# Paired first statistics, placeholder matrix products during the routing, early conversion of the second expert's weights, and a packed conversion code

**Trace summary.** The page is one execution under the profiler, slowest core; times in us unless marked ns, Lnnn a source line. Parts: engine busy times, 40 slices in busy tenths (PEclk is TensorE's granted clock), DMA queues, the critical chain, the costliest instruction groups (busy, mean ns, idle before and its releaser), DMA issues.

```text
span 603.0 us, 16488 instructions
## 1 busy us (share of the span) xinstructions
PE 524.2 (87%) x3930; PEld 434.8 (72%) x3931; DVE 335.0 (56%) x1153; ACT 333.5 (55%) x881; POOL 302.7 (50%) x335
## 2 busy tenths in 40 slices
PE   3788888888888247999999999999999999999981
PEld 2566676666676146888888888878888888888871
DVE  3688888888887782433535343353433443333342
ACT  1799999898897005344655544553634642434341
POOL 6447567566661124534656655454464464324212
PEclk9999999999999659999999999999999999999995
DMA  7731531332111150621446272162352112111112
GB/s 207 214 89 55 159 98 57 96 99 82 58 40 45 37 204 20 228 38 26 166 95 216 46 235 44 18 223 48 93 159 44 18 26 44 21 32 28 25 17 26
DMA packets 40027, 52.40 MB, mean 87 GB/s; under 512 B 5584, under 2 KB 34640, under 8 KB 39984
## 3 DMA queue, kind: packets, MB, share of 16 engines
q1 hardware_dynamic: 32496, 41.50, 21.8%
q0 software_dynamic: 7488, 10.39, 10.2%
HBM read 41.32 MB, written 10.56 MB: 86 GB/s over the span
## 4 chain that ended last, share of the span: by engine, by line
PE 59%; DVE 5%; issue 2%; ACT 0%; DVEq 0%; POOLq 0%; ACTq 0%
PE ps L1283 34%; PE ps L1297 12%; PE ps L1299 6%; PE ps L1341 5%; PE ps L1260 1%; DVE row_hot L977 1%; DVE hT L1068 0%; PE ps L1176 0%; POOLq L49 0%; DVE til_hot L971 0%; ACT y_small L712 0%; DVE upto L947 0%; DVEq L1013 0%; DVE row_f L975 0%; DVE y_out L1024 0%
## 5 line engine op out<-in xcount | busy, mean ns | idle before, releaser
L1283 PE MATMUL ps<-wts,xT 128*128 x896 | 215.2, 396 | 3.4 <-DVE xT L1018 2.3
L1283 PEld LDWEIGHTS ps<-wts,xT 128*128 128x128 f32 x896 | 166.6, 189 | 37.1 <-issue 4.3
L651 ACT ACTIVATE probs<-masked,neg_max 128x192 f32<-128x192 f32 x256 | 112.8, 445 | 6.1 <-DVE neg_max L802 6.1
L1297 PE MATMUL ps<-wts,hT 128*128 x298 | 110.4, 410 | 4.3 <-DVE hT L1068 4.3
L1053 DVE TENSOR_TENSOR hidden<-ps,gated 128x512 f32<-128x512 f32 x78 | 53.0, 689 | 103.8 <-PE ps L1283 63.0
L594 POOL DMA_INDIRECT out_dram<-y_out,add_row x39 | 62.5, 1603 | 89.6 <-DVE y_out L1024 68.6
L542 POOL TENSOR_TENSOR wts<-raw,wts 128x2048 f32 x14 | 64.5, 4606 | 40.7 <-DVE wts L1034 22.4
L1299 PE MATMUL ps<-wts,hT 128*128 x298 | 83.8, 281 | 0.0
L802 DVE CUSTOM_DVE_ANT_0 masked<-ps,mask 128x192 f32<-128x192 f32 x256 | 76.0, 352 | 7.0 <-PE ps L1108 4.3
L736 ACT ACTIVATE gated<-ps 128x512 f32<-128x512 f32 x78 | 46.0, 597 | 54.2 <-PE ps L1283 53.2
L1297 PEld LDWEIGHTS ps<-wts,hT 128*128 128x128 f32 x298 | 56.1, 188 | 17.2 <-issue 5.2
(11 more groups left out here) (159 smaller groups left out, 730.9 us busy)
## 6 DMA issues: line engine op xcount, KB each, us to landing
raw<-in_L_ffn_W_dram SPq DMA_DIRECT2D x24, 1024.0 KB, 5.2
v_in<-in_ctx_dram SPq DMA_DIRECT2D x16, 256.0 KB, 4.2
x_in<-in_x_dram SPq DMA_DIRECT2D x16, 128.0 KB, 2.1
k_in<-in_ctx_dram SPq DMA_DIRECT2D x16, 128.0 KB, 2.2
x_res<-in_x_dram SPq DMA_DIRECT2D x16, 128.0 KB, 2.8
out_dram<-x SPq DMA_DIRECT2D x16, 128.0 KB, 1.8
xn_rows_dram<-xn SPq DMA_DIRECT2D x16, 128.0 KB, 1.7
out_dram<-zero_rows SPq DMA_DIRECT2D x1, 896.0 KB, 6.0
```

The costliest lines, as they stand in the source:

```text
L651: ins = act.activation(probs[g][:, a // 2, :, a % 2, :], masked[g][:, a, :].rearrange("p (j c) -> p j c", j=3), ACT.Exp, scale=-1.0, bias= ...
L1283: ins = pe.matmul(ps_h[:, m, a, :], xT[n][:, x_part, c, :], w[:, part, c, HALF * a:HALF * a + HALF], start=first or not whole, stop=last)
L1297: pe.matmul(ps_out[:, :], hT[n][:, 0, c, :], w[:, c, :, :].rearrange("p a n -> p (a n)"), start=(c == cs[0]), stop=False)
```

**Starting point.**

| what | value |
|---|---|
| time, median of three executions | 600.3 us (600.24 to 602.12) |
| the profiled execution's own time, its span | 604.64 us, 603.0 us |
| mean granted TensorE clock | 0.967 of full speed |
| TensorE products busy | 524.2 us (87% of the span) |
| VectorE, ScalarE, GpSimd busy | 335.0, 333.5, 302.7 us |
| the chain that ended last: PE, DVE, issue | 59%, 5%, 2% |

**Reference program.**

```python
def _L0_xattn_ref(q, k, v, W_proj, b_proj):      # q = layernorm(x), k = v = ctx
    scores = jnp.einsum('bhqd,bhkd->bhqk', qh, kh) * scale
    scores = jnp.where(dist[None, None] > WINDOW, -jnp.inf, scores)
    y = jnp.einsum('bhqk,bhkd->bhqd', jax.nn.softmax(scores, axis=-1), vh)
    return y.transpose(0, 2, 1, 3).reshape(Bsz, Tlen, N_EMBD) @ W_proj.T + b_proj
def _L0_ffn_ref(x, Wg, W1, W3, W2):              # E = 8 experts, TOP_K = 2
    top_v, top_i = jax.lax.top_k(xf @ Wg, TOP_K)
    top_w = jax.nn.softmax(top_v, axis=-1)
    y = silu(xf @ W1[e]) * (xf @ W3[e]) @ W2[e]  # for each expert e, F = 1024
    return sum over the two chosen experts of top_w * y
x = x + _L0_xattn_ref(_layernorm(x), ctx, ctx, W_proj, b_proj)   # x: (8, 256, 256)
x = x + _L0_ffn_ref(_layernorm(x), Wg, W1, W3, W2)
```

**Change tried.**

- Start: the loads of `x` go ahead of those of `ctx`; the statistics of both first tiles are taken one behind the other, in buffers of their own, then both are normalised; the permutation and turning of the projection's weights move from the prologue into steps 1 to 3 of the attention.
- Routing: TensorE runs 4 and 3 placeholder products around the first turns, 8 ahead of the rank products, 36 behind them, 2 between chunks of the slot products, 20 (was 16) behind those.
- ScalarE runs a one-column Silu right behind the routing's Exp.
- The second expert's weights are converted ahead of the tile loop, not in its first tile.
- One packed value (expert times two plus slot; zero for none) stands in for three values loaded per conversion.
- A gather copies its row numbers behind a wait, not ahead of it.

```diff
-WARM_UP = (16, 4)
+WARM_UP = (4, 3, 8, 36, 2, 20, 4)
...
             for m in range(2):
                 load_x(0, m)
+            for m in range(2):
                 load_k(0, m)
...
+                pool.wait_ge(S["xT_lo_done"], times(t - 2))
                 pool.tensor_copy(gather_row[n][:, :], slot_tok[:, bass.ds(t, 1)]).then_inc(S["rows_read"], 1)
                 pool.wait_ge(S["rows_read"], times(t + 1))
-                pool.wait_ge(S["xT_lo_done"], times(t - 2))
...
-                is_first = pool.value_load(tile_tab[0:1, 2, bass.ds(t, 1)], min_val=0, max_val=1)
-                with pool.If(is_first > 0):
-                    expert = pool.value_load(tile_tab[0:1, 0, bass.ds(t, 1)], min_val=0, max_val=E - 2)
-                    to = pool.value_load(tile_tab[0:1, 3, bass.ds(t, 1)], min_val=0, max_val=1)
+                code = pool.value_load(tile_tab[0:1, 2, bass.ds(t, 1)], min_val=0, max_val=2 * E - 1)
+                with pool.If(code > 0):
+                    expert = pool.snap(code // 2, min_val=0, max_val=E - 1)
+                    to = pool.snap(code % 2, min_val=0, max_val=1)
...
-            convert(0, 0)
+            pool.wait_ge(S["w3_lo_done"], times(2))
+            w_lo(1, 1, 0)
             gather(UNROLL, 0)
-            convert(0, 2)
+            w_lo(1, 1, 2)
...
+                if (i, s) == (0, 1):
+                    permute_w()
...
             act.activation(ex[:, :], diff[:, :], ACT.Exp).then_inc(S["ex_done"], 1)
+            act.activation(silu_ready[:, :], diff[:, 0:1], ACT.Silu)
...
+            for n in range(2):
+                act.wait_ge(L[f"x2_out{n}"], landed(N_TILE // 2))
+                act.wait_ge(L[f"xn_out{n}"], landed(N_TILE // 2))
+            for m in range(3):
+                w_hi(1, 1, m)
             act.wait_ge(S["tables_done"], times(1))
...
-            stats1(0, 0)
-            first_normalise(0)
...
-            stats1(0, 1)
-            first_normalise(1)
+            for q in range(2):
+                stats1(0, q)
+            for q in range(2):
+                first_normalise(q)
...
             x_lo(0, 0)
+            dve.wait_ge(S["w_hi_done"], times(5))
+            dve.tensor_tensor(wts[:, 1, 1, MAT // 2:MAT], raw[1][:, :], wts[:, 1, 1, 0:MAT // 2].bitcast(F32), ALU.subtract)\
+                .then_inc(S["w3_lo_done"], 1)
...
             pe.wait_ge(S["consts_done"], times(1))
-            for a in range(4):
+            keep_warm(WARM_UP[0], ident, ident)
+            for a in (0, 2, 1, 3):
                 turn_round(0, a, ps[:, a, 0:D])
-            pe.wait_ge(S["w_perm_done"], times(2))
...
+            keep_warm(WARM_UP[1], ident, ident)
...
+                if (i, s) == (0, 2):
+                    turn_w()
...
+            keep_warm(WARM_UP[2], before, ones)
             pe.wait_ge(S["chosen_done"], times(1))
...
+            keep_warm(WARM_UP[3], before, ones)
...
+                if a % HOT_CHUNK == HOT_CHUNK - 1 and a < N_CHOICE - 1:
+                    keep_warm(WARM_UP[4], before, ones)
...
-            keep_warm(WARM_UP[0])
+            keep_warm(WARM_UP[5], before, ones)
```

More of the change, by code:

```diff
@@ L127, in attention_and_experts @@
         zero_rows = sb("zero_rows", [P, D + E], F32)
[L128 to L131, removed]
+        st1 = [sb(f"st1_{q}", [P, 6], F32) for q in range(2)]
+        mv1 = [sb(f"mv1_{q}", [P, 2], F32) for q in range(2)]
+        ve1 = [sb(f"ve1_{q}", [P, 1], F32) for q in range(2)]
+        rstd1 = [sb(f"rstd1_{q}", [P, 1], F32) for q in range(2)]
         st2 = sb("st2", [P, 6], F32)
@@ L166, in attention_and_experts @@
         gates = table("gates", N_CHOICE)
+        silu_ready = table("silu_ready", 1)
         gates_2nd = table("gates_2nd", N_TILE)
@@ L175, in attention_and_experts @@
         pad_row = table("pad_row", SLOT_COLS)
+        to_convert = table("to_convert", SLOT_COLS)
         tab_f = table("tab_f", 5, SLOT_COLS)
@@ L395, in rstd1_task @@
                 pool.wait_ge(S["ln1_stats"], times(b * 2 + q + 1))
-                pool.tensor_tensor(rstd1[:, :], ve1[:, :], neg_half[:, :], ALU.pow).then_inc(S["rstd1_done"], 1)
+                pool.tensor_tensor(rstd1[q][:, :], ve1[q][:, :], neg_half[:, :], ALU.pow).then_inc(S["rstd1_done"], 1)
             pool.memset(ident[:, :], 0.0).then_inc(S["pool_link"], 1)
@@ L408, in _ @@
                     .then_inc(S["pool_link"], 1)
-            rstd1_task(0, 0)
+            for q in range(2):
+                rstd1_task(0, q)
             pool.wait_ge(S["pool_link"], times(5))
@@ L414, in _ @@
                     .then_inc(S["consts_done"], 1)
-            rstd1_task(0, 1)
             pool.memset(zero_rows[:, :], 0.0).then_inc(S["pool_link"], 1)
@@ L450, in normalise @@
                 pool.wait_ge(S["rstd1_done"], times(b * 2 + q + 1))
-                pool.wait_ge(S["round_done"], times((b - 1) * 4 + 2 * q + 2))
+                pool.wait_ge(S["round_done"], times((b - 1) * 4 + 2 * q + 2 if b > 1 else 4))
                 pool.nop().then_inc(S["pool_waited"], 1)
-                pool.tensor_scalar(q_ln[q][:, :], x_in[q][:, :], mv1[:, 0:1], rstd1[:, 0:1],
+                pool.tensor_scalar(q_ln[q][:, :], x_in[q][:, :], mv1[q][:, 0:1], rstd1[q][:, 0:1],
                                    ALU.subtract, ALU.mult).then_inc(S["q_ln_done"], 1)
@@ L598, in convert @@
             def convert(t, m):
-                is_first = pool.value_load(tile_tab[0:1, 2, bass.ds(t, 1)], min_val=0, max_val=1)
-                with pool.If(is_first > 0):
-                    expert = pool.value_load(tile_tab[0:1, 0, bass.ds(t, 1)], min_val=0, max_val=E - 2)
-                    to = pool.value_load(tile_tab[0:1, 3, bass.ds(t, 1)], min_val=0, max_val=1)
+                code = pool.value_load(tile_tab[0:1, 2, bass.ds(t, 1)], min_val=0, max_val=2 * E - 1)
+                with pool.If(code > 0):
+                    expert = pool.snap(code // 2, min_val=0, max_val=E - 1)
+                    to = pool.snap(code % 2, min_val=0, max_val=1)
                     if m == 2:
-                        pool.wait_ge(S["w3_lo_done"], times(expert + 2))
-                    w_lo(expert + 1, to, m)
+                        pool.wait_ge(S["w3_lo_done"], times(expert + 1))
+                    w_lo(expert, to, m)
             for n in range(UNROLL):
@@ L636, in copy_round @@
             def copy_round(b, m, u, bank=ps_round):
-                act.wait_ge(S["round_done"], times(b * 4 + 2 * m + 1))
+                act.wait_ge(S["round_done"], times(b * 4 + 2 * m + 1 if b > 0 else m + 1))
                 act.activation(kT[u][:, :, P * m:P * m + P], bank.rearrange("p (c t) -> p c t", c=NC), ACT.Copy)\
@@ L671, in _, with permute_w @@
                 copy_round(0, a, 0, ps[:, 2 * a, 0:D])
[L672 to L676, removed]
+            def permute_w():
+                act.wait_ge(L["weights_in"], landed(3))
+                for r in range(2):
+                    src = w_nat[:, :, :].rearrange("p c (a e r d) -> p (c a) e r d", e=2, r=2, d=HD)
+                    dst = w_perm[:, :, :].rearrange("p c (a r e d) -> p (c a) r e d", e=2, r=2, d=HD)
+                    act.activation(dst[:, :, r, :, :], src[:, :, :, r, :], ACT.Copy).then_inc(S["w_perm_done"], 1)
             def step(i, s):
@@ L715, in convert @@
             def convert(t, m):
[L718 to L721, removed]
+                code = act.value_load(tile_tab[0:1, 2, bass.ds(t, 1)], min_val=0, max_val=2 * E - 1)
+                with act.If(code > 0):
+                    expert = act.snap(code // 2, min_val=0, max_val=E - 1)
+                    to = act.snap(code % 2, min_val=0, max_val=1)
                     if m < 2:
@@ L725, in convert @@
                         act.wait_ge(S["out_done"], times(t))
-                    w_hi(expert + 1, to, m)
+                    w_hi(expert, to, m)
+            for n in range(2):
[3 more added lines that the diff above has]
+                w_hi(1, 1, m)
             act.wait_ge(S["tables_done"], times(1))
@@ L766, in stats1 @@
                 dve.wait_ge(L[f"x_in{q}"], landed(b + 1))
-                dve.wait_ge(S["q_ln_done"], times(b * 2 + q))
+                dve.wait_ge(S["q_ln_done"], times(b * 2 + q - 1))
                 n = (b * 2 + q) * 2
-                dve.bn_stats(st1[:, :], x_in[q][:, :]).then_inc(S["ln1_link"], 1)
+                dve.bn_stats(st1[q][:, :], x_in[q][:, :]).then_inc(S["ln1_link"], 1)
                 dve.wait_ge(S["ln1_link"], times(n + 1))
                 dve.nop().then_inc(S["dve_waited"], 1)
-                dve.bn_aggr(mv1[:, :], st1[:, :]).then_inc(S["ln1_link"], 1)
+                dve.bn_aggr(mv1[q][:, :], st1[q][:, :]).then_inc(S["ln1_link"], 1)
                 dve.wait_ge(S["ln1_link"], times(n + 2))
-                dve.tensor_scalar(ve1[:, :], mv1[:, 1:2], EPS, float(HD), ALU.add, ALU.mult)\
+                dve.tensor_scalar(ve1[q][:, :], mv1[q][:, 1:2], EPS, float(HD), ALU.add, ALU.mult)\
                     .then_inc(S["ln1_stats"], 1)
```

(60 more changed lines are left out.)

**Estimate beforehand.** Prologue and attention, VectorE's routing chain and TensorE's tile loop were taken to set the end in sequence. 4.0 - 1.0 + 0.6 + 1.0 + 1.6 = 6.2 us gave 594.1 us, 8 in 10 between 591.0 and 597.5.

**Effect.** Run time went down by 0.67%.

The changed kernel takes 598.16 us (median of 20 runs, 594.59 to 600.75), the kernel before beside it 602.31 us (20 runs, 600.24 to 603.44). The ratio is 0.9933 with a 95% interval of 0.9916 to 0.9949: 4.0 us faster, between 3.1 and 5.1. The forecast was 6.2 us, from a time before of 600.3 us, which was the median of three runs.

A forecast was written before the change was run, and what follows sets the result against it.

The forecast's parts named there:

- The prologue: Start of the kernel: scores no longer wait for the projection's weights and start near 9.3 us instead of 13.29, minus 4.0 us.
- 1.0 us given back: Attention steps: permuting and turning the projection's weights there, with ScalarE nearly full, costs plus 1.0 us.
- The routing: Routing chain paced by VectorE: with the clock kept up, rank products and last slot products give 0.6 us.
- The forecast's way to a slower kernel: Routing: 36 placeholders at half clock delay slot products some 5 us, slow first steps eat prologue's gain; 602.5 us; slower, 0.05.
- The first tile: Tile loop's start: without table load and weight cast delaying hidden values, W3's second-half product becomes the limit, about 1.0 us sooner.
- the second tile's clock: Second tile's up-products, 7.30 us against 5.70 later: full clock expected after a shorter gap, minus 1.6 us.
- the first term: First tile of the loop: hidden values no longer delayed by table load and cast, about 1.0 us sooner.
- the second term: Second tile's up-products at full clock because the gap ahead of them is shorter, minus 1.6 us.
- The packed codes: Packed value replacing three loaded per conversion: claimed to lie off the path, no gain counted.

**Why the direction was right and a third of the gain was missing.**

**The main cause.** The kernel is faster because the attention starts earlier. The first scores no longer wait for the projection's weights and start at 8.88 instead of 13.29 us; with the prologue's part of the change alone the kernel took 599.33 us against 602.53 us, by the ratio of the runs 3.0 us (1.8 to 4.1) of the 4.0 us (3.1 to 5.1) that the whole change gives. (All gains here are by the ratio, which can differ by a few tenths from the difference of the medians.) The placeholder products at the start are not what does it: without them the scores start at 8.88 us too, and the kernel took 596.55 us against 601.68. In the traces all of the attention's gain is made in its first tile: its residual comes at 32.81 instead of 38.67 us, and from there both kernels take the same time per tile (11.03 us for the second). The trace of before ran 2.3 us over its median, so those 5.9 us are more than the typical gain.

**The prologue: 4.0 us less, 1.0 us given back, forecast 3.0 us.** The size is right, 3.0 us alone, but the way to it is in part luck. The forecast started the scores 4.0 us sooner, by an estimated 1 us from the paired statistics; they start 4.41 us sooner, since the query split ends 1.5 us sooner (8.82 us against 10.33). Up to the fourth scores the lead grows to 6.46 us (23.93 us against 30.39), which the forecast did not have: in the trace of before TensorE still ran at the lower level of its clock, 1.66 to 1.67 us for scores at 13.29, 17.64 and 24.02 us, and in the changed kernel's it was at the upper one from 18.87 us on, 0.93 us. That permuting and turning the weights inside the steps costs 1.0 us is not shown: the permutation's 0.71 us is there, and in the trace of another kernel with the same prologue TensorE stood 0.62 us for it. With the prologue alone 1.4 us were lost elsewhere, at the attention's end: its lead is 5.43 us at the first residual, 4.95 us at the last and 4.02 us at the last logits.

What the forecast did not see either is that the attention now needs the second batch's values earlier, which are queued behind 3 MB of expert weights. GpSimd waited 2.55 us for them in the changed kernel, and TensorE then 0.65 us for GpSimd; in another run of the same prologue they waited 5.24 and 3.33 us. With these values sent behind 1 MB instead of 3 the wait was gone and the kernel took 595.44 us against 601.68 us, a gain of 6.1 us (4.9 to 7.2). How much of the 2.1 us more than the changed kernel's gain is the wait's stays open: between the two traces the first tile's end differs by 1.72 us, and 1.10 us of that are there before the wait, from the clock.

**The routing: 0.6 us, not there.** From the last logits to the first up-products it is 28.05 us, against 28.07 before. The rank products did get shorter, 0.49 us instead of 0.80 us for the first, which ran at a granted clock of 0.50 (the forecast says 0.55). The forecast's way to a slower kernel, that the 36 placeholder products behind them hold the slot products back by 5 us, did not come: they ran in 8.20 us and were done 3 us ahead. But the placeholders between the slot products cost a third of a microsecond. And between the last residual and the last logits, where the forecast had put nothing, the trace of the changed kernel lost 0.9 us at the lower level of TensorE's clock: the two logits products took 1.00 and 0.99 us where they took 0.58 and 0.73 us before. The second took 0.99 us in all seven traces with the new prologue, also where the routing was left as before; whether the earlier attention or chance does it stays open. With the routing's new placeholders taken out the kernel took 597.79 us against 602.53 us, the same gain within its interval.

**The first tile: 1.0 us, and the second tile's clock: 1.6 us. This is the step that failed.** The forecast took the table load and the cast off the first tile and held that the hidden values would then wait for the up-products only, and that over the shorter gap TensorE would keep its full clock for the second tile. Table load and casts did go, but a new wait took their place. GpSimd's low half of the second expert moved to where VectorE still had three small operations to do; the last of them, 40 elements, took 4.48 us instead of 0.20 us, beside GpSimd's subtraction of 4.66 us, and the hidden values queued behind it on VectorE. So the gap did not get shorter: TensorE stood 1.60 and 0.46 us ahead of the second tile's up-products (1.27 and 0.77 before), these took 7.28 us (7.30 before), and from the first to the second tile's up-products it stayed at 9.25 us (9.08 before). With the three operations moved ahead of the conversion the last took 0.20 us again, the distance fell to 8.10 us, about the forecast's 1.0 us, and the kernel took 596.58 us against 602.53 us: 5.5 us of gain (4.4 to 6.7).

That the hold took the first term is shown; the second term is a matter of chance, which the forecast put as sure. With the hold in place and the same wait, the second tile's up-products took 7.28 us in one trace and 5.74 to 5.76 us in three others. There the distance from the first to the third tile's up-products is 18.57 to 18.69 us, against 20.19 in the changed kernel's trace and 20.05 before, so some executions of the changed kernel may have had these 1.6 us; whether the typical one did is not known.

The trace of before already showed such a hold: a cast of 32 elements on VectorE took 1.25 us beside two products on GpSimd of 2.48 us together, where another of that size took 0.18 us.

**The packed codes: forecast off the path.** Wrong by about 1.7 us, as far as traces can tell. ScalarE's time from the copy of a tile's rows to the conversion's second cast fell from 1.63 us of issuing to 0.59 us, two loaded values less. Before, the up-products of two tiles started after waits of 0.58 and 0.53 us which the trace gives to nothing but issue; with the prologue's part alone they are still there (0.57 and 0.53 us), in the changed kernel they are gone. From the third tile's up-products to the end it is 353.4 us before and 353.5 us with the prologue alone, 351.0 to 351.8 us in the six kernels with the packed code. No run has the code alone, and the gather's changed order is in all six as well, so the share of the code in these 1.7 us is argued.

**The sum.** 3.0 us from the prologue, nothing from the routing and, in the traces of before and after, nothing from the first tiles, some 1.7 us from the loop: 4.7 us, against 4.0 (3.1 to 5.1) measured and 6.2 forecast. The forecast time of 594.1 us missed by 4.1 us; 2.1 us of that are the gain, and 2.0 us the starting point, since twenty runs of before have a median of 602.31 us and not 600.3.

**What to carry to other kernels.**

When work is moved off a busy engine to an earlier point, look at what the other engines do at that point: a small operation with both inputs in SBUF (the on-chip memory) on VectorE, beside a long one on GpSimd, grew from 0.20 to 4.48 us here. When a stage is started earlier, list the transfers that its second round needs and see that they stand ahead of bulk loads in the queue. A gain forecast from a trace should be set against the spread of the kernel before, and three runs do not show it.

**What the runs showed of the hardware.**

VectorE's 40-element product took 4.48 us beside GpSimd's subtraction of 4.66 us, and 0.20 us away from it. It started 0.24 us behind the subtraction and ended with it. VectorE's two low halves of the hidden values, with one input from PSUM (the memory that TensorE writes), took 1.29 us together inside GpSimd's next subtraction, as elsewhere. A cast of 32 elements took 1.25 us beside GpSimd's products of 2.48 us for two, and 0.18 us away from them. The Trainium skill, "SBUF — State Buffer", section "Who interferes with whom", says that a VectorE instruction with two SBUF inputs contends with a GpSimd instruction that reads SBUF, and that the order of issue decides which of the two is held. The traces agree: the product that came second grew.

TensorE's clock at a stage's edge is not the same from run to run. With the same wait of about 2 us ahead of them the second tile's up-products took 7.28, 5.76, 5.76 and 5.74 us in four traces. At the start it is not either: with the same code up to there the second scores took 1.67 us in the changed kernel's trace and 0.93 us in those of the two runs with the small operations moved ahead. The Trainium skill, "TensorE: Matmul & The Clock Gate", Part 1, says of a kernel's start that the number of slow products varies from run to run. The scores at the start agree. The granted clock reads 1.00 in the trace of before while the scores took 1.66 us, and 0.93 us from 30.39 us on: there the lengths of the products tell the level, the column does not.
